# Opening of a decoder layer: other mask form in the first pass, another place for two fills and one product

### Which function is being tuned?

```python
x = x + attn(layernorm(x), Wq, Wk, Wv, Wo)             # causal, 16 heads of 8, rotary
x = x + xattn(layernorm(x), ctx, W_kv, W_q, W_proj, b)  # 16 heads, keys from ctx
x = x + ffn(layernorm(x), gate_w, w1, b1, w2, b2)       # top 2 of 8 experts per batch
# attn, for x of (4, 256, 128):
q, k = rotary(x @ Wq.T), rotary(x @ Wk.T); v = x @ Wv.T
a = einsum('bhqd,bhkd->bhqk', q, k) / sqrt(8)
a = where(triu(ones((256, 256), bool), k=1), -inf, a)
out = einsum('bhqk,bhkd->bhqd', softmax(a), v)
return out.reshape(b, s, h) @ Wo.T
```

### What was edited?

The step that fills the zero columns of V and makes the transposed mask (`constants` of batch 1, GpSimd) goes from between the first two normalisations to the end of the opening. In the first pass of the first batch the scores of a unit get one more product, identity times mask, on the 128 keys of the diagonal block, and VectorE takes one plain maximum of the whole unit; the other three batches keep the masked form. The queries' and keys' product of the fourth batch (`qk_self`, 0, 3) goes behind `max_turn` and `max_rows` of the first batch and the next half-group's units, its rotary step one half-group later, and the store of the third batch's queries behind the max rows.

```diff
--- before.py
+++ after.py
@@ -80,13 +80,13 @@
         extra.setdefault(half, []).append(step)
 
     start = [("keep_warm", 0, 0), ("ln_stats", 0, 0), ("constants", 0, 0), ("ln_apply", 0, 0), ("ln_turn", 0, 0),
-             ("ln_stats", 0, 1), ("constants", 0, 1), ("ln_apply", 0, 1), ("qk_self", 0, 0), ("ln_turn", 0, 1),
+             ("ln_stats", 0, 1), ("ln_apply", 0, 1), ("qk_self", 0, 0), ("ln_turn", 0, 1),
              ("ctx_turn", 1, 0), ("ctx_turn", 1, 1), ("qk_cast", 0, 0), ("ln_stats", 0, 2), ("qk_self", 0, 1),
              ("ln_apply", 0, 2), ("ln_stats", 0, 3), ("stack_fill", 0, 0)]
     start += [("q_select", 0, 0, g, u) for g in range(2) for u in range(2)]
     start += [("ln_turn", 0, 2)]
     start += [("q_select", 0, 0, g, u) for g in range(2, NG) for u in range(2)]
-    start += [("stack_put", 0, 1), ("stack_fill", 0, 1)]
+    start += [("stack_put", 0, 1), ("stack_fill", 0, 1), ("constants", 0, 1)]
     put(1, "v_self", 0, 0)
     put(2, "qk_self", 0, 2)
     put(2, "stack_get", 0, 1)
@@ -99,13 +99,13 @@
     put(6, "ln_turn", 0, 3)
     put(6, "v_cross", 1, 1)
     put(5, "stack_write", 0, 2, 1)
-    put(7, "stack_write", 0, 2, 0)
-    put(7, "qk_self", 0, 3)
     put(7, "max_turn", 0, 0)
     put(7, "max_rows", 0, 0)
+    put(8, "qk_self", 0, 3)
+    put(8, "stack_write", 0, 2, 0)
     put(8, "stack_read", 0, 2, 1)
     put(8, "stack_read", 0, 2, 0)
-    put(8, "rope", 0, 3)
+    put(9, "rope", 0, 3)
     put(9, "k_cross", 1, 2)
     put(9, "ctx_turn", 1, 3)
     put(10, "v_cross", 1, 2)
@@ -657,9 +657,9 @@
                     heads, t = unit_of(s, g, u)
                     nh = len(heads)
                     scores = psA[:, bank].rearrange("p (h k) -> p h k", h=nh)
-                    if s == 0:
-                        keys = (t + 1) * P
-                        if unit == 0:
+                    keys = (t + 1) * P if s == 0 else S
+                    if s == 0 and b > 0:
+                        if g == 0 and u == 0:
                             dve.wait_ge(row_mask_set, 1)
                         if unit >= 2:
                             dve.wait_ge(a_taken, unit - 1)
@@ -670,7 +670,7 @@
                                                             accum_out=negmax[:, b, h, t:t + 1])
                         last.then_inc(a_taken, 1)
                         continue
-                    dve.tensor_reduce(negmax[:, b, heads[0]:heads[-1] + 1:2, t], scores, AX_X, ALU.max, negate=True).then_inc(a_taken, 1)
+                    dve.tensor_reduce(negmax[:, b, heads[0]:heads[-1] + 1:2, t], scores[:, :, 0:keys], AX_X, ALU.max, negate=True).then_inc(a_taken, 1)
                 if kind == "max_rows":
                     bank, k = use[("max_turn", s, b)][0]
                     dve.wait_ge(misc_full[bank], k)
@@ -925,6 +925,8 @@
                     last.then_inc(q_selected, 1)
                 if kind == "scores_max":
                     u, bank = st["u"], unit % NA
+                    if unit == 0:
+                        pe.wait_ge(consts, 4)
                     if g == 0 and u == 0:
                         if job > 0:
                             pe.wait_ge(q_in[b], own_q(b) + 16 * NFILL * s)
@@ -935,9 +937,15 @@
                         pe.wait_ge(q_copied, (4, 7, 8)[unit])
                     heads, t = unit_of(s, g, u)
                     keys = (t + 1) * P if s == 0 else S
+                    by_product = s == 0 and b == 0
                     for i, h in enumerate(heads):
                         last = pe.matmul(psA[:, bank, i * keys:(i + 1) * keys], stackQ[0:ROWS, b, h, t * P:(t + 1) * P],
-                                         stackK[0:ROWS, b, h, 0:keys], start=True, stop=True)
+                                         stackK[0:ROWS, b, h, 0:keys], start=(not by_product or i == 0),
+                                         stop=not by_product, skip_group_check=True)
+                    if by_product:
+                        blocks = psA[:, bank].rearrange("p (h k) -> p h k", h=len(heads))[:, :, t * P:(t + 1) * P]
+                        last = pe.matmul(blocks, ident16[:, :], mask16[:, 0:len(heads), :], start=False, stop=True,
+                                         skip_group_check=True)
                     last.then_inc(a_full, 1)
                 if kind == "max_turn":
                     pe.wait_ge(a_taken, a_units_until(job))
```

### Where does the old version spend its time?

One profiled execution on the slowest core, in us unless ns is written; L12 is line 12 of the kernel. 1 busy time (PEld: TensorE's weight loads), 2 busy tenths in 40 slices (PEclk: granted clock), 3 DMA queues, 4 the chain that ended last, 5 costly groups with the idle time before them and its releaser, 6 DMA issues.

```text
span 181.4 us, 4454 instructions
## 1 busy us (share of the span) xinstructions
PE 163.8 (90%) x1536; PEld 119.2 (66%) x1536; DVE 130.1 (72%) x500; ACT 104.5 (58%) x218; POOL 67.6 (37%) x132
## 2 busy tenths in 40 slices
PE   5779996979999899599899989989999998989994
PEld 4458775756767566467667656756666465879983
DVE  4488499698798889688988988999965454642120
ACT  2055622157675666465667867778746765972351
POOL 6836929278911560241232223201261071124310
PEclk9988997999999999999999999999999999999999
DMA  5914264167176165154044145103503501705401
GB/s 155 291 21 127 69 154 131 45 155 194 19 184 174 34 137 130 44 141 108 18 123 115 29 105 125 40 4 101 166 7 90 171 0 30 234 29 171 125 29 29
DMA packets 23449, 18.39 MB, mean 101 GB/s; under 512 B 2428, under 2 KB 21372, under 8 KB 22780
## 3 DMA queue, kind: packets, MB, share of 16 engines
q1 hardware_dynamic: 22672, 17.20, 35.5%
q10 hardware_dynamic: 756, 0.92, 2.0%
HBM read 12.08 MB, written 2.29 MB: 79 GB/s over the span
## 4 chain that ended last, share of the span: by engine, by line
PE 61%; DVE 21%; issue 5%; POOL 4%; DMA 4%; SPq 2%; ACT 2%; POOLq 0%; DVEq 0%; ACTq 0%
PE psV L985 11%; PE psB L963 9%; PE psA L939 8%; DVE negmax L673 8%; PE psA L1029 6%; PE psV L1046 4%; PE psB L876 4%; DVE masked L667 3%; PE psM L853 3%; DVE xn L626 3%; PE psA L1046 2%; PE psA L922 2%; DMA stackQ<-hid 2%; PE psB L968 2%; SPq L397 2%
## 5 line engine op out<-in xcount | busy, mean ns | idle before, releaser
L807 ACT ACTIVATE E<-psB 128x512 f32<-128x512 f32 x112 | 62.2, 595 | 26.3 <-PE psB L968 16.0
L939 PE MATMUL psA<-stackK,stackQ 72*128 72x256 bf16 (+1 forms) x256 | 41.6, 261 | 6.1 <-DVE negmax L673 2.1
L673 DVE TENSOR_REDUCE negmax<-psA 128x2 f32<-128x512 f32 x64 | 40.6, 680 | 4.4 <-PE psA L939 4.2
L963 PE MATMUL psB<-stackQ,stackK 74*128 74x256 bf16 (+1 forms) x256 | 41.3, 259 | 0.6
L667 DVE CUSTOM_DVE_ANT_0 masked<-psA,row_mask 128x128 bf16<-128x128 f32 (+1 forms) x128 | 36.8, 347 | 6.0 <-PE psA L939 6.0
L939 PEld LDWEIGHTS psA<-stackK,stackQ 72*128 72x128 bf16 x256 | 21.7, 98 | 16.4 <-DVE negmax L673 4.6
L985 PE MATMUL psV<-E,V 128*18 128x256 f32 (+1 forms) x512 | 30.5, 356 | 0.0
L963 PEld LDWEIGHTS psB<-stackQ,stackK 74*128 74x128 bf16 x256 | 21.8, 97 | 7.4 <-ACT E L807 3.1
L523 POOL TENSOR_SCALAR rstd<-mv 128x2 f32<-128x2 f32 x12 | 2.7, 227 | 56.0 <-DVE mv L621 56.0
L985 PEld LDWEIGHTS psV<-E,V 128*18 128x18 f32 x512 | 11.9, 97 | 13.0 <-issue 6.5
L968 PE MATMUL psB<-mask16T,ident 128*128 128x256 bf16 (+1 forms) x48 | 14.8, 309 | 0.0
(11 more groups left out here) (112 smaller groups left out, 249.3 us busy)
## 6 DMA issues: line engine op xcount, KB each, us to landing
stackK<-scratch SPq DMA_DIRECT2D x18, 192.0 KB
stackQ<-hid SPq DMA_DIRECT2D x36, 64.0 KB
w1s<-w_dram SPq DMA_DIRECT2D x8, 258.0 KB, 2.8
w2s<-w_dram SPq DMA_DIRECT2D x8, 256.0 KB, 4.1
stackQ<-scratch SPq DMA_DIRECT2D x2, 576.0 KB
stackK<-hid SPq DMA_DIRECT2D x16, 64.0 KB
scratch<-parts_ctx SPq DMA_DIRECT2D x12, 64.0 KB
stackQ<-scratch ACTq DMA_DIRECT2D x1, 576.0 KB
```

The costliest lines, as they stand in the source:

```text
L673: dve.tensor_reduce(negmax[:, b, heads[0]:heads[-1] + 1:2, t], scores, AX_X, ALU.max, negate=True).then_inc(a_taken, 1)
L807: act.activation(dst, psB[:, bank].rearrange("p (h q) -> p h q", h=dst.shape[1]), ACT.Exp, scale=SCALE).then_inc(b_taken, 1)
L939: last = pe.matmul(psA[:, bank, i * keys:(i + 1) * keys], stackQ[0:ROWS, b, h, t * P:(t + 1) * P], stackK[0:ROWS, b, h, 0:keys], start=Tru ...
L963: last = pe.matmul(psB[:, bank, i * n:(i + 1) * n], stackK[:, b, h, t * P:(t + 1) * P], stackQ[:, b, h, q0:S], start=(s == 1 or i == 0), s ...
```

### How long did it take before?

| what | before |
| --- | --- |
| time, median of 3 runs | 182.52 us (182.29 to 182.76) |
| the profiled execution | 183.2 us |
| its span | 181.4 us |
| TensorE matmul busy | 163.8 us (90%) |
| VectorE busy | 130.1 us (72%) |
| ScalarE busy | 104.5 us (58%) |
| GpSimd busy | 67.6 us (37%) |
| matmul busy from 0 to 13.9 us | 9.46 us |
| matmul busy from 20.2 to 29.3 us | 7.10 us, VectorE 8.40 us |
| matmul busy from 29.3 to 38.0 us | 7.34 us, VectorE 7.04 us |
| matmul busy from 38.0 to 52.0 us | 13.87 us, VectorE 11.67 us |

### What happened to the run time?

Faster: a run takes 1.0% less time than it did.

The changed kernel took 180.56 us in the median of six runs (179.57 to 182.10) beside 183.15 us of the kernel before in six runs (182.29 to 186.35). The ratio is 0.9898 with a 95% interval of 0.9851 to 0.9945: about 1.0% faster, by more than the measurement's uncertainty. The runs of one kernel scatter by 2 us and more: of the changed kernel three took 179.57 to 179.59 us and three 181.54 to 182.10. So differences under 0.4% are not read from medians here; the traces, one of each kernel, carry the detail.

The account below looks back on a forecast made before the run. Until 38 us short chains between VectorE, GpSimd and TensorE bound the kernel, then TensorE. Gains of 1.05 us (fill), 0.4 us (maxima) and 0.7 us (order) sum to 2.15 us: 182.5 becomes 180.4 us, range 178.9 to 182.1 us.

Parts of the forecast that it names:

- the late fill of V: Opening, second batch's normalisation: without GpSimd's memset of V beside it, the first batch's rotary products start about 1.05 us earlier.
- plain maxima in the first batch: First batch's scores: VectorE saves 1.3 us over four groups, TensorE pays 1.75 us with some slack; net gain 0.4 us.
- the order: Transposed maxima ahead of the fourth batch's product: VectorE's 1.63 us idle falls to 0.4, TensorE waits 0.6; gain 0.7 us.
- That the fill would slow no maxima: The fill's new place, where VectorE reads maxima from PSUM: the memset was expected not to slow VectorE there.
- That the saving reaches the end: From 38 us on TensorE is nearly always busy, so what the opening saves should shorten the whole kernel.
- The way to the other side: First batch's scores: TensorE is the limit, mask products (1.75 us) and wait (0.6 us) eat the gains: 183.4 us; slower had 0.06.

### Why was the prediction right, and where a step of it missed?

The forecast was 180.4 us, from 182.5 us, as the sum of three gains: 1.05 us from the late fill of V, 0.4 us from plain maxima in the first batch, 0.7 us from the order. The median was 180.56 us, and the direction and the size came out. That the sum fits is in part luck: the late fill by itself brought about 1.9 us where 1.05 was forecast, and in the times the other two steps added nothing to it where 1.1 us was forecast.

**The main cause of the measured gain is the late fill of V.** By itself it brought the kernel to 180.47 us, a ratio of 0.9898 to the kernel before, the same as the whole change; with the fill put back into its old place the changed kernel kept a ratio of only 0.9960 (interval 0.9926 to 0.9994), which is what the other two steps bring without it. The mechanism was read rightly: GpSimd's memset of V, 1.12 us, began 0.02 us behind the second batch's normalisation on VectorE, which then took 1.75 us in place of 0.60, and the first rotary products stood behind it. (The forecast took 1.05 us from rows that give 1.15 and did not say why.) Without the memset the third batch's normalisation starts 1.03 us earlier in the trace of the changed kernel and 0.98 us earlier in that of the late fill alone (15.84, 14.81 and 14.86 us), against 1.05 forecast. That the fill would slow no maxima in its new place also held: two plain ones, the second beside it, took 1.28 us, as long as elsewhere. The ratio of the late fill alone stands for about 1.9 us (interval 1.2 to 2.6) where the trace explains 1.0 us. The rest is left open, and the granted clock does not explain it: among the runs that kept it full, the late fill alone took 180.01 to 180.57 us (four runs) and the kernel before, measured beside it, 181.73 to 182.07 us (four runs), 1.7 us between the medians.

**That the saving reaches the end** was forecast because TensorE is busy from 38 us on. It held: the span fell by 3.6 us where 2.6 us had been won by the first exponential. The last 1.0 us came late and was not forecast: at 74.11 us the kernel before had TensorE wait 1.58 us for a transfer of the queries, and the changed one did not. This wait stands in none of the other seven traces, whichever edit they lack, so none of the three steps is shown as what removed it.

**The plain maxima: the clock was left out.** The forecast had VectorE save 1.3 us, TensorE pay 1.75 us with some slack, and 0.4 us left over. The durations were right (0.60 us for a maximum, 0.22 and 0.11 us for the mask products). But with the late fill and the old order, the way from the third normalisation to the first exponential fell from 22.97 us with masked maxima to 21.33 us with plain ones, by 1.64 us. With masked maxima TensorE idles at that point, in that trace its granted clock fell to 0.50 (1.2 GHz), and the fourth batch's product took 3.33 us where it takes 1.73 us at the full clock. Mask products that gave nothing but work, with masked maxima and the old order, kept the clock full and already gave 1.0 of the 1.64 us; the plain maxima themselves are then worth the other 0.64 us. So where the clock would fall, TensorE's added work, booked as a cost, was the larger gain. In the new order the idle products did not hold the clock: it fell, and the same way took 24.30 us. The Trainium skill, page "TensorE: Matmul & The Clock Gate", section "What's actually happening", says that the chip sets the array's clock by how busy TensorE has been recently. By that rule, the traces agree: in five traces with masked maxima the clock fell in four, and in the fifth, with idle products in the old order, it stayed at 1.00; in the three with plain maxima and mask products it stayed at 1.00 from 29 to 38 us. Yet this is the gain of the runs whose clock would fall. With the late fill alone the mean granted clock was 1.000 in four of six runs, at 180.01 to 180.57 us, and 0.988 and 0.991 in two, at 181.91 and 181.76. With plain maxima and the old order the three faster runs took 179.78 to 180.07 us: about 0.2 us less than the four at the full clock, and 1.8 us less than the two others. It fits this that in the times the late fill alone (ratio 0.9898) and the whole change (0.9898) are equal. From run to run the clock goes the same way: the kernel with idle products in the old order kept it full in twelve of twelve runs, the changed one in six of six, the late fill alone in four of six, the kernel before in six of 42. The last two differ by the fill alone, so the fill has a part in the clock too.

**The order: the step that failed.** The forecast read VectorE's idle time of 1.63 us ahead of the transposed maxima as something to win, subtracted 0.4 us that would stay and 0.6 us that TensorE would wait, and booked 0.7 us (the three make 0.63). With the old order put back into the changed kernel the same way, from the third normalisation to the first exponential, took 21.33 us against 21.29 us, a gain of 0.04 us. Behind the first exponential the profiled run with the old order was 0.5 us longer, 0.28 us of it a wait for a transfer, and the times of the two kernels neither show nor exclude so much. That would be a gain of another kind than the one forecast. Two sizes were off. The idle time of 1.63 us was itself stretched by the lower clock; with the full clock and the old order it is 0.82 us with plain maxima, and 0.45 us with masked ones and idle mask products, as short as the new order made it. And TensorE's new wait for the last maximum is 1.21 us, twice the 0.6 forecast. Worse, the gain or loss hangs on the maxima: with masked ones the same order took 184.84 us, 2.1% more than the late fill alone, since TensorE then waits 1.83 us, its clock falls, and the product behind the wait takes 3.41 us on the path. (Part of the 2.1% is an opening that was late by 1.9 us in the profiled run for another reason, and perhaps in half of the runs.) Of the 3.49 us that this cost between the third normalisation and the first exponential against the changed kernel, 2.60 us are the lower clock.

**The way to the other side**, that mask products on a TensorE without slack would eat the gain at 183.4 us (its terms, 182.5 and 1.75 and 0.6 less 1.05, make 183.8), did not happen: TensorE's matmul time from 20.2 to 29.3 us went from 7.10 to 8.42 us, and still the third batch's product of queries and keys started 1.06 us earlier in the chain (21.69 and 22.75 us), with the whole gain of the fill kept.

### What carries over to other kernels?

Look at what GpSimd does beside a short VectorE instruction on a path of latencies: a memset that nobody needs soon cost 1.15 us there, and moving it to where VectorE reduces from PSUM brought by itself the ratio of the whole change. Before a kernel is judged by one trace, compare the mean granted clock of its other runs: the trace of the late fill alone was one of the two runs in six in which the clock fell, and by it the plain maxima with their mask products look worth 1.6 us, where among runs at the full clock they are worth about 0.2. Before an idle time is booked as a gain, ask at which clock it was measured, and put the wait that the new order gives to the other engine against it in full. Two edits that each look separable can depend on each other: here the new order does no harm with the plain maxima and their mask products, and costs 2.1% without them.

### What did the runs show of the hardware?

- The idle work on TensorE shortened a way that it lengthened by count: 1.75 us more of products, 1.0 us less from the third normalisation to the first exponential, with the granted clock at 1.00 in place of a fall.
- Ahead of the fall TensorE worked 1.05 of 2 us (27 to 29 us, late fill alone) or 0.79 of 2 us (27 to 29 us, kernel before), and with masked maxima in the new order the fall came in a stretch with 0.34 of 2 us (31 to 33 us). The changed kernel's 0.79 of 2 us from 29 to 31 us was followed by no fall, so the busy share of such a stretch does not tell the two apart.
- The first batch's product of queries and keys took 1.97 us in six traces and 3.75 and 3.52 us in two, though the views of the profile write the granted clock as 1.00 there; the sixteen warming products ahead of it were the same. The 1.00 is no record: the clock's records in these two traces begin, at full speed, only at 11.25 and 10.17 us, and in five of the others at 5.16 to 6.31 us (the sixth has none). The product of 3.75 us had ended before that start (10.66 us), the one of 3.52 us (7.04 to 10.56 us) just saw it. So a mean clock of 1.00 does not vouch for the opening.
- The third normalisation came 1.9 us later in those two traces than in the changed kernel's, which is about as much as its runs scatter (179.57 to 182.10 us). A wait of 1.84 us for the context's transfer made another trace late, by 1.4 us. That one of the two is the cause of the scatter is argued, not shown.
